# Normalising two images ahead in the second expert stage, and other slots for the gate work in both

**Profile.** The page is one execution under the profiler, slowest core; times in us unless marked ns, Lnnn a source line. Parts: engine busy times, 40 slices in busy tenths (PEclk is TensorE's granted clock), DMA queues, the critical chain, the costliest instruction groups (busy, mean ns, idle before and its releaser), DMA issues. The chain is left out here.

```text
span 3845.5 us, 81269 instructions
## 1 busy us (share of the span) xinstructions
PE 3551.6 (92%) x27552; PEld 1462.4 (38%) x27552; DVE 2576.4 (67%) x4657; ACT 1838.7 (48%) x3213; POOL 1691.5 (44%) x1762
## 2 busy tenths in 40 slices
PE   5999969999999999999996899999699999999998
PEld 3555533333333333333332344444333333333333
DVE  5888858888888888888885566665344444444443
ACT  3555534444444444444443223232466666666665
POOL 4555524444444444444444233331454445445543
PEclk9999989999999999999998999999899999999999
DMA  1111134444444444444443677775333333333332
GB/s 65 50 56 50 51 103 106 106 106 106 106 106 106 106 106 106 106 106 106 106 103 80 110 119 116 117 118 91 90 92 85 72 86 91 88 73 82 91 92 53
DMA packets 244203, 356.38 MB, mean 93 GB/s; under 512 B 131248, under 2 KB 138288, under 8 KB 243376
## 3 DMA queue, kind: packets, MB, share of 16 engines
q1 hardware_dynamic: 239408, 345.65, 40.5%
q10 hardware_dynamic: 4608, 8.39, 0.8%
HBM read 308.09 MB, written 45.83 MB: 92 GB/s over the span
## 5 line engine op out<-in xcount | busy, mean ns | idle before, releaser
L338 POOL TENSOR_TENSOR F_total<-F_total,F_weighted 128x512 f32<-128x512 f32 x640 | 814.1, 1272 | 1310.1 <-DVE F_weighted L554 789.8
L687 PE MATMUL F_h_bank<-F_xs,F_w_hi 128*128 128x512 f16 x3072 | 1171.2, 381 | 27.5 <-DVE F_hidden L533 23.7
L688 PE MATMUL F_h_bank<-F_xs,F_w_lo 128*128 128x512 f16 x3072 | 1166.0, 380 | 0.0
L698 PE MATMUL F_o_bank<-F_hidden,F_w_out 128*64 128x512 f32 x4096 | 1005.7, 606 | 19.9 <-DVE F_hidden L533 17.2
L399 ACT ACTIVATE F_silu<-F_h_bank 128x512 f32<-128x512 f32 x1024 | 608.6, 597 | 799.6 <-PE F_h_bank L688 796.2
L533 DVE TENSOR_TENSOR F_hidden<-F_silu,F_h_bank 128x512 f32<-128x512 f32 x1024 | 685.6, 685 | 169.5 <-ACT F_silu L399 162.9
L395 ACT ACTIVATE F_hidden<-F_h_bank,F_b 128x512 f32<-128x512 f32 x1024 | 646.4, 686 | 317.1 <-PE F_h_bank L688 313.5
L687 PEld LDWEIGHTS F_h_bank<-F_xs,F_w_hi 128*128 128x128 f16 x3072 | 300.4, 98 | 662.8 <-issue 258.8
L1537 DVE TENSOR_TENSOR C_products<-C_y_bank,C_t 128x512 f32<-128x512 f32 x512 | 318.0, 684 | 223.3 <-PE C_y_bank L1599 223.3
L698 PEld LDWEIGHTS F_o_bank<-F_hidden,F_w_out 128*64 128x64 f32 x4096 | 242.7, 136 | 548.9 <-issue 415.8
L688 PEld LDWEIGHTS F_h_bank<-F_xs,F_w_lo 128*128 128x128 f16 x3072 | 301.0, 98 | 262.1 <-issue 2.2
(11 more groups left out here) (173 smaller groups left out, 3810.5 us busy)
## 6 DMA issues: line engine op xcount, KB each, us to landing
F_gate_bc<-gate_rows SPq DMA_DIRECT2D x768, 256.0 KB, 6.5
C_windows<-padded SPq DMA_DIRECT2D x256, 152.0 KB, 5.6
A_x_cm<-in_x SPq DMA_DIRECT2D x64, 128.0 KB, 2.7
A_x_half<-in_x SPq DMA_DIRECT2D x64, 128.0 KB, 2.6
rows<-A_out SPq DMA_DIRECT2D x32, 256.0 KB, 2.0
F_x_ln<-rows SPq DMA_DIRECT2D x32, 256.0 KB, 11.5
F_x<-rows SPq DMA_DIRECT2D x32, 256.0 KB, 5.3
rows<-F_y SPq DMA_DIRECT2D x32, 256.0 KB, 5.6
```

The costliest lines, as they stand in the source:

```text
L338: nc.gpsimd.tensor_tensor(total[:, c, :], total[:, c, :], weighted[:, k % 2, :], ALU.add).then_inc(added, 1)
L687: nc.tensor.matmul(dst, w_hi[m][:, w:w + 128], cols, start=True, stop=False)
L688: nc.tensor.matmul(dst, w_lo[m][:, w:w + 128], cols, start=False, stop=True).then_inc(h2_ready if m else h1_ready, 1)
L698: last = nc.tensor.matmul(o_bank[64 * e:64 * e + 64, g % 2, :], w_out[:, column(u), :], hidden[:, u % ring, :], start=n < 2, stop=n >= upp ...
```

**Timings so far.**

| what | value |
| --- | --- |
| time, median of 3 | 3846.58 us |
| profiled execution: time / span | 3847.28 / 3845.5 us |
| busy over the span: PE, DVE, ACT, POOL | 92%, 67%, 48%, 44% |
| first expert stage, 800 to 1800 us: PE, DVE, ACT, POOL busy | 963.1, 865.5, 437.3, 461.6 us of 1000 |
| second expert stage, 2950 to 3650 us: PE, DVE, ACT, POOL busy | 656.4, 305.7, 456.7, 347.3 us of 700 |
| granted TensorE clock in both stretches | 1.00 |
| waits of PE on F_hidden (DVE), 800 to 1800 us: line 687, line 698 | 16.1 us in 21, 11.2 us in 21 |

**Computes.**

```python
def _L0_ffn_ref(x, gate_w, gate_b, w1, w2, w3):       # 16 experts, hidden 128
    probs = jax.nn.softmax(jnp.einsum('bsd,de->bse', x, gate_w) + gate_b, axis=-1)
    top_probs, top_idx = jax.lax.top_k(probs, 2)
    top_probs = top_probs / jnp.sum(top_probs, axis=-1, keepdims=True)
    dispatch = jnp.sum(jax.nn.one_hot(top_idx, n_experts, dtype=x.dtype) * top_probs[..., None], axis=-2)
    hidden = jax.nn.silu(jnp.einsum('bsd,edh->bseh', x, w1)) * jnp.einsum('bsd,edh->bseh', x, w2)
    return jnp.einsum('bseo,bse->bso', jnp.einsum('bseh,eho->bseo', hidden, w3), dispatch)
...
def _L1_ffn_ref(x, Wr, br, ln_g, ln_b, W1, b1, W2, b2):   # 8 experts, hidden 256
    weights, top_idx = # the two largest softmax(xt @ Wr + br), divided by their sum
    xn = (xt - mu) * jax.lax.rsqrt(var + LN_EPS)
    xe = xn[None, :, :] * ln_g[:, None, :] + ln_b[:, None, :]
    h = jax.nn.gelu(jnp.einsum('end,edh->enh', xe, W1) + b1[:, None, :], approximate=False)
    y = jnp.einsum('enh,ehd->end', h, W2) + b2[:, None, :]
    # out = sum over the two chosen experts of weight * y
...
x = x + _L0_conv_ref(_ln_c(x), ...)
t = _to_tokens(x); t = t + _L0_ffn_ref(_ln_t(t), ...)      # first expert stage
x = x + _L1_conv_ref(_ln_c(x), ...)
t = _to_tokens(x); t = t + _L1_ffn_ref(_ln_t(t), ...)      # second expert stage
```

**Patch.** The second expert stage (`gelu`) normalises image i+2 instead of i+1 while it works on image i, in slots 9 to 20 instead of 0 to 7. The transpose of x, the router, the choice of experts and the gates for image i+1 move from slots 14 to 24 to slots 2 to 13, and the transpose of the gates from slot 28 to slot 18 (`at_columns - 1`), where it waits for the y_bank read of the image before (`y_bank_read` i*2) and no longer for that of this image's first half (i*2+1). `turn_total` and `residual` stand one or two slots earlier. Loads of x run one image further ahead, and images 0 and 1 are both normalised before the first. In the first stage the x transpose, the router and the chain behind it stand one slot later each, and the transpose of the gates at slot 27 instead of 25.

```diff
--- before.py
+++ after.py
@@ -83,13 +83,15 @@
     eps = 1e-5
 
     if gelu:
-        at_sum, at_centre, at_square, at_variance, at_norm = 1, 3, 4, 5, 7
-        at_turn, at_high, at_router, at_top, at_tanh, at_gates = 14, (15, 16), 19, (20, 20, 20, 20), 23, 24
-        at_half, at_residual, at_channels, at_last, at_last_residual, at_columns = 23, 25, 27, 7, 8, 29
+        ahead = 2
+        at_add, at_sum, at_centre, at_square, at_variance, at_norm = 9, 12, 13, 15, 17, 20
+        at_turn, at_high, at_router, at_top, at_tanh, at_gates = 2, (3, 4), 6, (8, 9, 10, 10), 12, 13
+        at_half, at_residual, at_channels, at_last, at_last_residual, at_columns = 22, 23, 27, 6, 7, 19
     else:
+        ahead = 1
         at_sum, at_centre, at_square, at_variance, at_norm = 0, 1, 3, 5, 6
-        at_turn, at_high, at_router, at_top, at_tanh, at_gates = 10, (11, 13), 15, (16, 17, 18, 19), 21, 22
-        at_half, at_residual, at_last, at_last_residual, at_columns = 23, 24, 6, 7, 26
+        at_turn, at_high, at_router, at_top, at_tanh, at_gates = 11, (12, 14), 16, (17, 18, 19, 20), 22, 23
+        at_half, at_residual, at_last, at_last_residual, at_columns = 23, 24, 6, 7, 28
 
     def before_in_bank(u):
 
@@ -241,8 +243,8 @@
                     sp.dma_start(y_dest[i], y[q][:, :]).then_inc(y_out[q], 16)
 
             def sample(i, q, half, first, left):
-                if gelu and left > 1:
-                    load_x(i + 2, q)
+                if gelu and left > 2:
+                    load_x(i + 3, 1 - q)
                 if not gelu and left > 1:
                     load_x_ln(i + 2, q)
                 if not gelu and left:
@@ -261,6 +263,7 @@
                 sp.dma_start(dst, src).then_inc(loaded, 16)
             if gelu:
                 load_x(1, 1)
+                load_x(2, 0)
             else:
                 load_x_ln(1, 1)
                 load_x(0, 0)
@@ -341,19 +344,23 @@
             def sample(i, q, half, first, left, tail=False):
                 for u in range(6 if tail else ups):
                     k = u - (upp + lag + 1)
-                    if u == 0 and left and gelu:
-                        add_more(i + 1, 1 - q, half + q)
+                    if gelu and u == at_add and left > 1:
+                        add_more(i + 2, q, half + 1)
                     if k % upp == 0 and not (first if k < 0 else tail):
                         add_pair(i, k // upp)
-                    if u == at_centre and left:
-                        centre(i + 1, 1 - q)
-                    if u == at_norm and left:
-                        norm(i + 1)
+                    if u == at_centre and left >= ahead:
+                        centre(i + ahead, q if gelu else 1 - q)
+                    if u == at_norm and left >= ahead:
+                        norm(i + ahead)
 
             if gelu:
                 add_more(0, 0, 0)
             centre(0, 0)
             norm(0)
+            if gelu:
+                add_more(1, 1, 0)
+                centre(1, 1)
+                norm(1)
             each_sample(pool, samples, sample)
             sample(samples, 0, samples // 2, False, 0, tail=True)
 
@@ -406,9 +413,9 @@
                         y_to_channels(i - 1, 1 - q, half - 1 + q, 1)
                     if gelu and u == at_channels:
                         y_to_channels(i, q, half, 0)
+                    if u == at_square and left >= ahead:
+                        square(i + ahead)
                     if left:
-                        if u == at_square:
-                            square(i + 1)
                         if u in at_high:
                             x_high(i + 1, 1 - q, at_high.index(u))
                         if u == at_tanh:
@@ -429,6 +436,8 @@
                 act.wait_ge(b1_ready, 1)
             tanh_of_margin(0)
             gate_columns(0, 0, 0)
+            if gelu:
+                square(1)
             each_sample(act, samples, sample)
             sample(samples, 0, samples // 2, False, 0, tail=True)
 
@@ -592,13 +601,13 @@
                         residual(i - 1, 1 - q, half - 1 + q, 1)
                     if u == at_residual:
                         residual(i, q, half, 0)
+                    if u == at_sum and left >= ahead:
+                        row_sums(i + ahead, q if gelu else 1 - q, half + q)
+                    if u == at_variance and left >= ahead:
+                        row_squares(i + ahead)
                     if left:
                         if u == 8 and gelu:
                             copy_x(i + 1, 1 - q)
-                        if u == at_sum:
-                            row_sums(i + 1, 1 - q, half + q)
-                        if u == at_variance:
-                            row_squares(i + 1)
                         if u in at_high:
                             x_low(i + 1, 1 - q, at_high.index(u))
                         if u == at_top[0]:
@@ -635,6 +644,9 @@
                     without_first(0)
                     find_second(0)
             make_gates(0)
+            if gelu:
+                row_sums(1, 1, 0)
+                row_squares(1)
             each_sample(dve, samples, sample)
             sample(samples, 0, samples // 2, False, 0, tail=True)
 
@@ -665,7 +677,7 @@
 
             def turn_gates(n, i):
                 pe.wait_ge(gates_ready, n + 1)
-                at_least(pe, y_bank_read, i * 2 + 1)
+                at_least(pe, y_bank_read, i * 2 + (not gelu))
                 nc.tensor.transpose(y_bank[:, 0:128], gates[:, :, :].rearrange("p e g -> p (e g)"), identity[:, :]
                                     ).then_inc(gates_turned, 1)
 
@@ -702,7 +714,9 @@
             def turn_total(i, c, left):
                 pe.wait_ge(added, (i * 2 + c + 1) * adds)
                 at_least(pe, y_bank_read, i * 2 + c)
-                if left or not c:
+                if gelu and left and not c:
+                    pe.wait_ge(gate_ready, i + 2)
+                if not gelu and (left or not c):
                     pe.wait_ge(gate_ready, i + c + 1)
                 if left and not c and not gelu:
                     pe.wait_ge(logits_read, i + 2)
```

**Outcome.** Run time went down by 3.2%.

The kernel after takes 3724.81 us (median of 4 runs, 3724.41 to 3727.90) against 3847.09 us of before: 122.3 us less, a ratio of 0.9684 with a 95% interval of 0.9668 to 0.9701. It is faster, and by more than twice what was forecast (3790 us, 3772 to 3815).

A forecast was written before the change was run, and what follows sets the result against it. TensorE was taken to bound both expert stages, so only its waits could be given back: 3846.6 - 63 + 6 + 8 - 8 = 3790 us, with 3772 to 3815 eight times in ten.

The forecast's parts named there:

- TensorE bounds both expert stages and only its waits can be given back: Both expert stages: TensorE is busy 656 of 700 us in the second, 963 of 1000 in the first, its work unchanged.
- the gate transpose's wait for the read of y_bank: Second expert stage, once an image: 0.96 us waiting for ScalarE to read y_bank, expected to go with the transpose at slot 18.
- the y transpose's wait for the residual: Second expert stage, once an image: 1.07 us behind the norm's late sums of squares on VectorE, expected to go.
- their size, 2.03 us an image: Second expert stage: both TensorE waits together, over 31 images, were to give back 63 us.
- 0.2 us an image for new waits in the second stage: Second expert stage: the moved choice of experts makes VectorE late elsewhere and opens new waits, costing 6 us in all.
- 8 us once for norming image 1 as well: Ahead of the second expert stage's image 0: its x transpose waits for most of a 10.7 us norm chain.
- The first stage gives 8 us and 12 at most: First expert stage: the gate transpose's 0.4 us wait an image goes, 12 us at most over 31 images, counted as 8.
- The strongest way to slower: Slots 12 to 15: late sums, centring and squares stall ScalarE's gelu and TensorE 2.5 us an image, 3860 us; slower 0.05.

**Why the prediction was right and wrong.**

It forecast 3790 us, 57 us less; the kernel took 3724.8, 122.3 less. The direction was right, and so was the reason for it, that TensorE's waits are what can be given back; the time lies outside the stated range. Two things made the gain. In the second expert stage TensorE's two waits an image went, that of the gate transpose for the read of y_bank and that of the y transpose for the residual, and a short third stall with them, which gave 70.5 us. In the first, VectorE's small operations no longer stood still so long behind GpSimd's adds and no longer stood ahead of a hidden block, and the gate transpose no longer waited, which gave 48.0 us where 8 were forecast.

**TensorE bounds both expert stages and only its waits can be given back: right.** Its busy share in the second stage went from 656 to 700 us of 700, and the time of an image from 34.78 to 32.08 us.

**Second stage, the gate transpose's wait for the read of y_bank and the y transpose's wait for the residual go: right; their size, 2.03 us an image: too small.** This is the term that was mis-sized there. It took the idle times of the records, 0.96 and 1.07 us. By the starts of matmuls they cost 1.12 and 1.24 us, and a third stall of some 0.3 us, which the records list with a third of its length or not at all, went too: 2.70 us an image. With the gate transpose alone put back in its old slot, the records show 0.95 us of idle time and an image took 1.11 us more. The profile's end of a matmul is modelled and lies 0.16 us behind the moment at which the next one could start: 512-column f16 matmuls are drawn 0.38 us long and start 0.22 us apart. The Trainium skill, page "Perfetto Trace Analysis", section "Identifying the Most-Contended Engine", says that matmul busy time is no good measure of how close TensorE is to its peak, because pipelined instructions look smaller in the trace. The traces agree that busy time misleads, but here the matmuls look longer and not smaller, and so each wait looks 0.16 us too short.

**0.2 us an image for new waits in the second stage: wrong.** None opened. VectorE's chain of choosing experts stands elsewhere there and is held up longer, for 2.7 us an image instead of 1.0 (lines 489, 521 and 528 of the kernel after took 1.30, 0.95 and 1.09 us), but TensorE waited for nothing of it.

**What norming two images ahead is for.** The prediction took the norm's row sums of squares on VectorE, in front of the weighing, for the cause of the y transpose's wait, and they were: in the kernel before with only these sums moved behind the residual, and the norm's last step with them, the wait went. But the norm's chain then ended too late for the x transpose, which waited 2.57 us, and the kernel took 88 us more. About half of that was TensorE's clock, which was 1.2 GHz behind the wait in 28 of 30 images. So one image ahead the chain had no slack to be moved this way, and two images ahead neither transpose waits. Whether another order would do with one image was not tried.

**8 us once for norming image 1 as well: the wait was right, the clock behind it was left out.** The x transpose in slot 2 of image 0 waited 8.27 us:

```profile
2690.20 1.11 PE L665 MATMUL F_x_bank<-F_identity,F_norm 128*128 128x128 f32 x4 [8.27 <-POOL F_norm L331]
...
2691.11 0.63 PE L699 MATMUL F_h_bank<-F_xs,F_w_hi 128*128 128x512 f16 x1
...
2691.54 0.63 PE L700 MATMUL F_h_bank<-F_xs,F_w_lo 128*128 128x512 f16 x1
```

Products start 0.43 us apart instead of 0.22 both ahead of this wait and for 4 us behind it, as the granted clock there is 0.50. By their starts TensorE lost some 1.3 us to the clock ahead of the wait and 3.0 behind it, against some 1.6 us at the same place of the kernel before: 2.6 us more. The stage gave 70.5 us where 31 x 2.70 is 83.7, so 13 us are missing. The wait and the clock are 11 of them, and some 1 us more is that the second image and the last three took only 34.5 to 34.6 us in the kernel before and so had less to give. The last microsecond stays open, and that it is the wait and the clock was not tried by itself.

**The first stage gives 8 us and 12 at most: wrong, it gave 48.** This is the step that failed most, and the main cause of the miss. The prediction saw the gate transpose's wait of 0.4 us. It counted nothing for moving the choice of experts by one slot, and took VectorE's 87% and TensorE's waits for hidden blocks only as a reason to count less. The runs show otherwise. The gate transpose at slot 27 alone gave 15.4 us and the chain one slot later alone 21.2. Together they give 48, since the chain alone only lets TensorE come earlier to a transpose that waits longer (0.74 us instead of 0.40).

What made TensorE wait for hidden blocks was that VectorE's small operations stood still while GpSimd added: a multiply of 0.29 us took 1.38, an operation on 8 elements a partition 0.87 instead of 0.16, both until an add of GpSimd ended. With the adds cut to an eighth of their columns (0.32 us each instead of 1.27) and the gate transpose at slot 27, but the chain in its old slots, both were short and TensorE had no wait in 1000 us. An image took 45.33 us, against 47.20 with the gate transpose moved and whole adds, and 46.17 in the kernel after, in which two of these operations are still held up by 0.4 us together.

So the one-slot shift works by moving small operations out from under most of GpSimd's adds, and the making of the gates from in front of the hidden block that the next outputs wait for. These two cannot be parted wholly: with the making of the gates alone moved behind that block, an image took 0.75 us less, and the same move brought the operation on 8 elements to the very end of the add, 0.27 us instead of 0.87.

The Trainium skill, page "SBUF — State Buffer", section "Who interferes with whom", says that a VectorE instruction with two SBUF inputs, or one input in a two-port mode, and a GpSimd instruction that reads SBUF block each other whole, the later one waiting. The traces agree where the inputs tell the case: the multiply with both inputs in SBUF ended 0.15 us behind the add, and the products with one input in PSUM, lines 533 and 554, took 0.69 us under an add as without one. The operation on 8 elements has one input in SBUF and ended 0.03 us behind the add; whether it ran in a two-port mode no run here shows.

**The strongest way to slower did not occur.** ScalarE's squares behind a late chain of sums were to stall TensorE by 2.5 us an image in the second stage; TensorE had no wait at all in 700 us there.

Of the 65 us between forecast and measurement 40 are the first stage, 21 the second (70.5 against 49), and of the remaining 4 us 1 is the convolution stages' and 3 are between the medians and the profiled spans.

**What to carry to other kernels.**

Price a wait of TensorE by the starts of the matmuls around it less their usual distance, not by the idle time in the records, and look for distances that are too long where no wait is listed. Before taking an engine's waits as the price of a high busy share, look at its small operations one by one: one that takes about five times its twin's time, as two did here, and ends with an instruction of another engine, is likely held by it, and a slot more or less can free it. Two moves that each pass a wait on to the other's place must be priced together.

**What was not expected of the hardware.**

- VectorE and GpSimd: operations of 128 elements a partition with two SBUF inputs took up to 1.38 us instead of 0.29, and one of 8 elements 0.87 instead of 0.16, each to the end of a 1.27 us add of GpSimd. A reduction under such an add (0.28 us) and operations with an input in PSUM (0.69 us) took as long as ever.
- The clock of TensorE: with a wait of 2.57 us in every image, in a stretch that was busy else, the clock was 1.2 GHz behind the wait in 28 of the 30 images from the second on (0.72 over 6 us in one of them), and about half of the 2.74 us that an image then lost was the clock's. In the two others the same wait left it at 1.00, and the image was 1.4 us shorter. The waits of about 1 us of the kernel before left it at 1.00.
